# Another partition order for the two operand loads of a projection

**Profile.** One profiled execution on the slowest core, in us unless ns is written; L12 is line 12 of the kernel. 1 busy time (PEld: TensorE's weight loads), 2 busy tenths in 40 slices (PEclk: granted clock), 3 DMA queues, 4 the chain that ended last, 5 costly groups with the idle time before them and its releaser, 6 DMA issues.

```text
span 13599.3 us, 191789 instructions
## 1 busy us (share of the span) xinstructions
PE 8996.4 (66%) x68304; PEld 4847.9 (36%) x68304; DVE 5359.2 (39%) x7025; ACT 3763.5 (28%) x5412; POOL 3599.5 (26%) x2637
## 2 busy tenths in 40 slices
PE   3999999386656666666666666666666666666542
PEld 1444444353333333333333333333333333333210
DVE  2222222275444444444444444444444444444310
ACT  0111100253333333233333333333333333333210
POOL 1211211153232223222322322222322223222210
PEclk6999999698888787878887888787878888888765
DMA  8555553255555555555555555555556555556543
GB/s 74 90 96 94 91 99 62 49 147 158 156 161 157 158 161 161 154 160 159 159 158 160 160 158 161 157 159 157 161 157 162 156 159 156 162 157 162 156 130 102
DMA packets 1491694, 1915.94 MB, mean 141 GB/s; under 512 B 88513, under 2 KB 1138241, under 8 KB 1482497
## 3 DMA queue, kind: packets, MB, share of 16 engines
q1 hardware_dynamic: 1490816, 1904.55, 55.6%
HBM read 1130.35 MB, written 774.05 MB: 140 GB/s over the span
## 4 chain that ended last, share of the span: by engine, by line
issue 50%; POOL 17%; SPq 9%; DMA 2%; PE 2%; DVE 2%; ACT 1%; POOLq 0%; DVEq 0%; ACTq 0%
POOL gs L853 10%; POOL y L848 5%; POOL xn L842 2%; SPq L744 2%; DMA yt<-Y 2%; SPq L757 2%; SPq L738 2%; SPq L759 1%; SPq L766 1%; SPq L773 1%; PE dw L1164 1%; SPq L729 1%; PE front L1123 0%; DVE cw L987 0%; PE front L1133 0%
## 5 line engine op out<-in xcount | busy, mean ns | idle before, releaser
L1164 PE MATMUL dw<-ct,cw 128*128 128x363 f16 x18432 | 3600.8, 348 | 0.0
L853 POOL TENSOR_TENSOR gs<-g,gs 128x1090 f16<-128x1090 f32 x768 | 1778.6, 2316 | 5304.8 <-ACT gs L929 5304.8
L1179 PE MATMUL pd<-yt,c_W 128*64 128x512 f16 x3072 | 648.2, 511 | 3090.0 <-DMA yt<-Y 3090.0
L1164 PEld LDWEIGHTS dw<-ct,cw 128*128 128x128 f16 x18432 | 1803.7, 105 | 1672.9 <-issue 766.4
L1038 DVE TENSOR_TENSOR g<-dw,g 128x363 f32<-128x363 f32 x2304 | 1210.6, 531 | 2875.9 <-PE dw L1164 2366.2
L554 PE MATMUL psC<-xn,c_Wc 128*128 (+1 forms) x9216 | 2042.0, 384 | 133.3 <-DVE img L493 89.6
L923 ACT ACTIVATE g<-mid,c_w1g 128x363 f32<-128x363 f32 x2304 | 1171.8, 558 | 3155.6 <-PE mid L1149 3109.4
L848 POOL TENSOR_TENSOR y<-unfolded,y 128x512 f16<-128x512 f32 x768 | 1025.2, 1358 | 2208.6 <-ACT y L917 2208.6
L929 ACT ACTIVATE gs<-g 128x1090 f16<-128x1090 f32 x768 | 853.0, 1111 | 1857.4 <-DVE g L1038 1033.5
L554 PEld LDWEIGHTS psC<-xn,c_Wc 128*128 128x128 f16 x9216 | 902.4, 98 | 1261.4 <-issue 133.5
L1179 PEld LDWEIGHTS pd<-yt,c_W 128*64 128x64 f16 x3072 | 125.1, 123 | 3395.8 <-DMA yt<-Y 3071.1
(11 more groups left out here) (98 smaller groups left out, 5839.4 us busy)
## 6 DMA issues: line engine op xcount, KB each, us to landing
Gd<-gs SPq DMA_DIRECT2D x768, 545.0 KB, 14.0
gt<-Gd SPq DMA_DIRECT2D x768, 545.0 KB
ct<-Y SPq DMA_DIRECT2D x384, 562.0 KB, 18.5
Y<-y SPq DMA_DIRECT2D x192, 1056.0 KB, 16.4
yt<-Y SPq DMA_DIRECT2D x768, 264.0 KB
img<-in_x SPq DMA_DIRECT2D x32, 2048.0 KB, 24.4
raw<-in_x SPq DMA_DIRECT2D x64, 1024.0 KB, 18.1
xs<-img SPq DMA_DIRECT2D x32, 2048.0 KB, 18.9
```

Source lines behind the costliest of these rows:

```text
L853: nc.gpsimd.tensor_tensor(gs[S % 3][:, 1], g[S % 2][:], gs[S % 3][:, 0], ALU.subtract).then_inc(glo, 1)
L1164: last = nc.tensor.matmul(dw[:, b, 0:NB], cw[S % 3][:, wi, q, :], view(ct[G % 3][:], s * Y1W + b * NB + (q // 2) * TP + q % 2, [[1, NB]]), ...
L1179: nc.tensor.matmul(pd[C * h:C * h + C, :], a["W3"][:, wi, k, :], view(yt[k][:], 16 * h * TP, [[TP, 16], [1, 32]]), start=(k == 0 and wi == ...
```

**Old kernel.**

- time, median of 3 runs: 13,595.78 us (13,591.34 to 13,631.33)
- the profiled execution's own time: 13,601.37 us
- its span: 13,599.3 us
- TensorE busy (matmul): 8,996.4 us, 66%
- VectorE / ScalarE / GpSimd busy: 39% / 28% / 26%
- mean granted TensorE clock: 0.818 of full speed
- DMA moved: 1,915.94 MB, mean 141 GB/s
- share of the SyncE queue's packets in 16 engines' time: 55.6%

**Task.**

```python
# layer 0: a 4x4 convolution, its weight synthesized from small gates
x = x + _L0_conv_ref(_gn(x), L0_conv_gates)
# layer 1
x = x + _L1_conv_ref(_gn(x), ...)

def _L1_conv_ref(x, w_in, fft_w, w1, w3, w5, w_out):      # HID = 192
    x = _conv(x, w_in, 0, 1)                              # 64 -> 192 channels
    xp = x.reshape(b, c, hp, P, wp, P).transpose(0, 1, 2, 4, 3, 5)   # 16x16 patches
    x = jnp.fft.irfft2(jnp.fft.rfft2(xp) * fft_w, s=(P, P)) ...      # filtered, put back
    x1 = _conv(x, w1, 0, c)                               # depthwise 1x1, 3x3, 5x5
    x3 = _conv(x, w3, 1, c)
    x5 = _conv(x, w5, 2, c)
    g = jax.nn.gelu(x1, approximate=False)
    return _conv(jnp.concatenate([g * x3, g * x5, x1], axis=1), w_out, 0, 1)  # 576 -> 64
```

**Change tried.** The two operand loads list their DRAM source in another order of dimensions, so that other rows land in each of the 128 partitions; the outermost dimension is 16 long for `gt` (before 8) and 64 for `yt` (before 2). The same rows of the same length are moved. The weights that the projection multiplies with are laid out on the host in the matching order.

```diff
                 sp.dma_start(gt[k][:], dram(a["Gd"], (n % RING) * GDN + k * P * 32 * GW + at * 32 * GW,
-                                            [[512 * GW, 8], [2 * GW, 16], [1, 2 * GW]])).then_inc(d_in[k], 16)
+                                            [[2 * GW, 16], [512 * GW, 8], [1, 2 * GW]])).then_inc(d_in[k], 16)
                 sp.dma_start(yt[k][:], dram(a["Y1"], (n % RING) * Y1N + at * 2 * HID * Y1W + k * C * Y1W + 1 + TP,
-                                            [[HID * Y1W, 2], [Y1W, C], [1, 32 * TP]])).then_inc(d_in[k], 16)
+                                            [[Y1W, C], [HID * Y1W, 2], [1, 32 * TP]])).then_inc(d_in[k], 16)
...
-    d["w1c"] = w1.reshape(KC, C)[:, p % C].T
+    d["w1c"] = w1.reshape(KC, C)[:, p // 2].T
...
-    d["w3"] = np.concatenate([wx, wx])
-    d["wg"] = wg.transpose(2, 0, 3, 1, 4).reshape(P, KC, C)
+    d["w3"] = np.repeat(wx, 2, 0)
+    d["wg"] = wg.transpose(0, 3, 2, 1, 4).reshape(P, KC, C)
```

**After the run.** The edit saved 26.4% of the run time.

The changed kernel takes 10,016.42 us (9,997.92 to 10,030.99, 4 runs), the kernel before 13,609.28 us in the same comparison: a ratio of 0.7359, 95% interval 0.734 to 0.7377. The forecast was 11,100 us, 10,500 to 12,000. The direction held; the time lies under the range.

The account below looks back on a forecast made before the run. It took the projection's operand transfers, crowded on few DMA engines, to bound the kernel where the change acts. 2,717 + 400 + 15 x 520 + 230 = 11,150 us, taken as 11,100, range 10,500 to 12,000.

Parts of the forecast that it names:

- the low traffic of the tail: After the last depthwise matmul at 13,116.7 us: loads moving only 101 GB/s, about 5.6 of 16 DMA engines busy.
- 520 us for each of 15 images: Predicted time of each image after the first, in place of 667 us before.
- 400 us from the first image: Time of the first image, which carries no projection, read as 2,717.3 to about 3,117 us.
- 80 to 96 us of projection work: Projection work per image, added to the first image's 400 us; 1,539 / 16 = 96, less at the 0.96 clock.
- 30 us of waits: Waits left per image in the predicted 520 us, allowed because 106 MB per image would need 212 GB/s.
- The other terms: Parts of the total besides the 15 images: 2,717 us before depthwise work, 400 for the first image, 230 for the tail.
- The sum: The prediction's total over the whole kernel: 2,717 + 400 + 15 x 520 + 230 = 11,150 us, taken as 11,100.
- The fear that the bytes would not fit in time: Per image, 106 MB in 500 us needs 212 GB/s, some 77% of all engines at the present rate.

**Why the prediction was right in direction and too slow in size.**

**The main cause of the gain: the loads left a few overfull DMA engines.** Listing the two operand loads so that gt (the gates) runs on 16 DMA engines instead of 8, and yt (the filtered values) on 16 instead of 2, took the kernel from 13,609.28 to 10,016.42 us. The prediction read the low traffic of the tail as a transfer being dealt out along its outermost dimension, gt over 8 engines and yt over 2. That held. The packets of the SyncE queue rise by 16,896 = 768 x (8 + 14), one for each further engine of each load. The old row order, with only yt spread, as two transfers of outermost length 64, took 10,723.49 us against 13,687.63 for the kernel before beside it, and the new row order, with both loads cut so that they run on 8 and 2 engines again, took 13,551.73. With few engines the new order of the rows is worth 1% there, if it is the order at all; the number of engines brings the rest. The Trainium skill's page "DMA: Bandwidth & Descriptors", in "Why a DMA increments its semaphore by 16 and not by 1", says that the engine count is the largest number up to 16 that divides the slowest dimension of both sides, and that a transfer issued from SyncE takes the lowest-numbered engines. By that rule gt and yt share their engines; the traces agree, with 2 and 8 packets in flight for 22% and 16% of a steady image before, and 10 for only 1%. They agree on the divisor too: in the kernel with both loads cut again, yt's outermost length of 62 gave two engines by the packet count: 1,498,496 on the queue, 12 fewer per step than with both loads on 16.

**The two engines that carried both loads bounded an image.** An estimate from the packet durations before gives them about 307 us of yt, 156 us of gt and 271 us of other traffic per image, 734 us, where an image took 671. With gt alone spread, the same estimate left 656 us on them and the image took 619.8; at the longer packets that this kernel itself shows it is 707 us. With yt alone spread, the eight engines of gt had 515 us at that kernel's own packets, and the image took 493.5. So the packets' times come to 4 to 14% more than the image, and the estimate is a close bound and not an exact one. The mean DMA share of 0.58 showed none of this.

**Where an image's 220 us went.** On the average of images 2 to 15, TensorE's idle time before a step's first projection matmul fell from 178 to 33 us, its busy time from 428 to 381 and its other idle time from 65 to 37. The same matmuls took less busy time as the granted clock rose, from 0.81 to 0.94 in the same stretch of 2,000 us. The clock rose with every cut in that wait: 178 us per image before, 142 with gt alone spread, 61 with yt alone spread and 33 after went with 0.81, 0.83, 0.89 and 0.94. In the trace before, four projection matmuls took 1.06 us (1.2 GHz) after TensorE had sat idle for 5.95 us, and 0.64 (2.4 GHz) after 1.45:

```profile
7005.23 1.06 PE L1179 MATMUL pd<-yt,c_W 128*64 128x512 f16 x4 [5.95 <-DMA yt<-Y]
...
7037.85 0.64 PE L1179 MATMUL pd<-yt,c_W 128*64 128x512 f16 x4 [1.45 <-DMA yt<-Y]
```

**The step that failed: 520 us for each of 15 images.** The prediction took 400 us from the first image, which has no projection, added 80 to 96 us of projection work and 30 us of waits. The other terms stood: 2,717.0 us before the first depthwise matmul, 393.3 us for the first image where 400 was said, and a tail of 225.9 us where 230 was said, a figure for which the prediction gave no working. But the images took 450.7 us, and the last 350.4, so 14 x 69.3 + 169.6 = 1,140 us too much was counted.

- *The projection's work was added to a time that had room for it.* The first image keeps TensorE idle for 69 of its 393 us, mostly waiting for results of VectorE. With the operand loads left out and every matmul kept (on zeros), an image took 406.3 us: about 63 us of projection matmuls lengthened it by 14 over that run's first image (392.4), since the other idle time fell from 68 to 34. This is 66 to 82 us of the miss per image. Of that, 17 to 33 us is that the work itself is 63 us and not 80 to 96: the 96 was measured at the old clock, and it added up the rows of yt's and gt's matmuls, which overlap (together they cover 85 us of an image before, and 66 after).
- *What the loads still cost was put too low.* 450.7 - 406.3 = 44 us per image, not 30; that took 14 us of the miss back. The wait for operands alone is 33 us and so near the 30; another 8 us are longer matmuls (381 us of busy time against 373, at a clock of 0.94 against 0.97), and 3 are other idle time. Whether the zeros have a part in the higher clock is not shown.
- *The first image was read as 400 us, and lasts 392 to 393.* The end of that image was estimated from the first yt load at 3,142.5 us, which is issued 33 us into the next image.
- *The last image is shorter.* It prepares no next image, as the code shows (`has_front` holds only for `w == 0` there): 350.4 us, and 308.8 without loads. The sum counted it like the rest.

**The fear that the bytes would not fit in time was half right.** The sum left room because 212 GB/s was some 77% of what the engines would give at their rate of before. They gave 237 GB/s, which is 86% by that rate, but the DMA share was 0.96, as packets took longer than before. The engines are nearly always at work now; that they bound the image is not shown, as the only run with less traffic, the one without the loads (a tenth shorter per image), also takes away the wait for them.

**What to carry to other kernels.**

Before tuning what waits for a load, look at the outermost length of its access patterns. Here lengths of 2 and 8 ran on 2 and 8 DMA engines, 16 and 64 on 16, and 62 on only 2, so a long dimension is not enough by itself. Two such transfers piled up on the same engines, and the mean DMA share hid it. The count of small packets on the page told how many engines a kind of transfer used (in three further kernels it came out as expected to the last packet), and cutting a transfer into halves of another outermost length tested it without moving a row. When work is added to a stage that has idle gaps on the same engine, add what does not fit into the gaps, not the work itself, and look at the last round of a loop on its own.

**What the runs showed of the hardware.**

Packets took longer in the kernel that keeps all engines busy, which the sum had not foreseen. From the packet records of one steady image each:

```
mean ns of a packet of       528 B   2,112 B   4,360 B
before (DMA share 0.58)       43.6     100.4     204.0
after  (DMA share 0.97)       60.0     139.5     233.0
```

So the rate per busy engine of the half-loaded stretch was too high for the full one: 159 GB/s at a share of 0.58 would give 274 at 1.0, and the steady part after reached 237 at 0.96. It is no ceiling for every mix of packets: near the end of the last image, where no packets of 528 B are left, the kernel after moved 307 GB/s at a share of 1.04 (packets on one engine overlap, so a share can pass 1).

```profile
core 0: us, PE busy (x) PEld busy (x) DVE busy (x) ACT busy (x) POOL busy (x), PEclk, DMA share, GB/s
...
9600.00:9700.00 100.00, 94.32 (x733) 45.61 (x731) 54.03 (x69) 41.17 (x64) 36.08 (x16) 0.98 1.04 307
```

What slows the packets was not tried.
